# Expansion of an expert layer as three 16 bit products, one TensorE signal a tile

**Profiler page.** How to read it: one execution, slowest core, us unless ns; L and a number is a source line. 1 busy time by engine, 2 the same in 40 slices (tenths; PEclk the granted TensorE clock), 3 DMA queues, 4 the chain that set the end, 5 groups by cost and what they waited for, 6 DMA issues and landing times.

```text
span 293.4 us, 7546 instructions
## 1 busy us (share of the span) xinstructions
PE 237.7 (81%) x1867; PEld 214.1 (73%) x1868; DVE 179.8 (61%) x961; ACT 180.7 (62%) x536; POOL 177.1 (60%) x296
## 2 busy tenths in 40 slices
PE   2898988999979628999999999999999999940000
PEld 2566866787758528999999999999999999930000
DVE  0037577778785773658733343565696698867763
ACT  2266657677456539769696464655556896847063
POOL 8200038688888888888888888888666556570000
PEclk9999999999969977999999999999999999995555
DMA  4899102212213244232249976753998495312405
GB/s 137 223 331 278 42 9 83 66 48 81 82 48 95 60 127 124 74 81 75 65 132 271 266 213 195 211 180 109 328 337 259 137 323 179 102 46 90 126 0 143
DMA packets 44770, 42.38 MB, mean 144 GB/s; under 512 B 5408, under 2 KB 33488, under 8 KB 44736
## 3 DMA queue, kind: packets, MB, share of 16 engines
q1 hardware_dynamic: 40416, 33.10, 38.8%
q0 software_dynamic: 4320, 8.92, 8.8%
HBM read 27.89 MB, written 12.01 MB: 136 GB/s over the span
## 4 chain that ended last, share of the span: by engine, by line
PE 55%; DVE 23%; ACT 8%; issue 6%; DVEq 5%; DMA 1%; SPq 0%; ACTq 0%
PE bank L531 18%; PE bank L520 17%; PE bank L391 6%; PE bank L418 3%; DVE sum_stats L1018 3%; DVEq L1004 3%; PE bank L505 2%; ACT rows L595 2%; PE bank L377 2%; DVE pair L1010 2%; ACT pair L675 2%; PE bank L382 2%; DVE negmax L728 1%; PE bank L528 1%; DVE sum_moments L1021 1%
## 5 line engine op out<-in xcount | busy, mean ns | idle before, releaser
L665 ACT ACTIVATE h<-bank,b_cols 128x128 f32<-128x128 f32 x284 | 81.3, 371 | 41.2 <-PE bank L520 40.3
L1144 POOL DMA_INDIRECT returned<-x,slot_back x71 | 72.2, 1016 | 33.3 <-POOL pause_out L1130 16.8
L531 PE MATMUL bank<-w_all,h 128*128 x568 | 79.3, 282 | 0.0
L520 PE MATMUL bank<-slot_xT,w_now 128*128 128x128 f32 x568 | 76.6, 279 | 0.0
L1137 POOL DMA_INDIRECT slots<-rows,slot_of x64 | 63.4, 990 | 17.8 <-POOL pause_out L1130 17.8
L520 PEld LDWEIGHTS bank<-slot_xT,w_now 128*128 128x128 f32 x568 | 70.7, 196 | 0.1
L531 PEld LDWEIGHTS bank<-w_all,h 128*128 128x128 f32 x568 | 69.0, 192 | 1.0
L1130 POOL MEMSET pause_out<- 1x200 f32 x131 | 33.4, 255 | 33.9 <-DVE rows L846 33.8
L980 DVE TENSOR_SCALAR x<-bank,slot_gate 128x128 f32<-128x128 f32 x71 | 24.6, 347 | 27.1 <-PE bank L531 26.9
L675 ACT ACTIVATE pair<-pair,sum_shift,sum_rstd 128x128 f32<-128x128 f32 x62 | 25.6, 490 | 16.2 <-DVE sum_shift L993 16.2
L728 DVE TENSOR_REDUCE negmax<-bank 128x1 f32<-128x128 f32 (+3 forms) x32 | 14.8, 488 | 20.0 <-PE bank L392 19.1
(11 more groups left out here) (153 smaller groups left out, 310.3 us busy)
## 6 DMA issues: line engine op xcount, KB each, us to landing
w_now<-in_L_ffn_w_dram SPq DMA_DIRECT2D x47, 256.0 KB, 3.2
slot_x<-slots SPq DMA_DIRECT2D x71, 65.0 KB, 2.1
w_all<-in_L_ffn_w_dram SPq DMA_DIRECT2D x16, 256.0 KB, 5.4
pair<-returned SPq DMA_DIRECT2D x16, 256.0 KB, 3.2
x<-n_L_attn_embeddings_dram SPq DMA_DIRECT2D x8, 256.0 KB, 4.2
rows<-rows SPq DMA_DIRECT2D x8, 256.0 KB, 2.7
returned<-x,slot_back POOLq DMA_INDIRECT x71, 3.1
slots<-rows,slot_of POOLq DMA_INDIRECT x64, 2.3
```

Of the source, the lines that this page charges most:

```text
L520: m = nc.tensor.matmul(o, w1_now[:, s, cols], slot_xT[:, s % RING, :], start=True, stop=True)
L531: m = nc.tensor.matmul(o, h[:, s % RING, c * P:(c + 1) * P], w2_c, start=False, stop=(c == FC - 1))
L665: m = nc.scalar.activation(h[:, s % RING, cols], psH[s][:, cols], ACT.Gelu, bias=b1_cols[:, c:][:, bass.ds(first, 1)])
L1144: g_.indirect_dma_start(returned, bass.IndirectOffsetOnAxis(ap=slot_back[:, j:j + 1], axis=0), y[:, j % Y_RING, :], None).then_inc(y_retur ...
```

**Old kernel.**

| what | value |
|---|---|
| time, median of 3 | 296.78 us (296.03 to 298.47) |
| profiled execution, its own time | 295.19 us |
| its span | 293.4 us |
| mean granted TensorE clock | 0.926 |
| TensorE matmul busy | 237.7 us (81%) |
| ScalarE busy | 180.7 us (62%) |
| VectorE busy | 179.8 us (61%) |
| GpSimd busy | 177.1 us (60%) |

**Reference program.**

```python
x = layernorm(x + softmax(mask((x @ W_Q) @ (x @ W_K).T / sqrt(128))) @ (x @ W_V))
logits = (x @ gate_w + gate_b) / 0.9              # 8 experts
p = softmax(logits masked to its two largest)
h = gelu(x @ w1[e] + b1[e])                       # w1: 8 x 128 x 512, erf gelu
ffn = sum over the two experts of p[e] * (h @ w2[e] + b2[e])   # w2: 8 x 512 x 128
out = layernorm(x + layernorm(ffn) * ln_g + ln_b)
```

**Modification.** w1 is loaded once (into the space of a later buffer), and each expert's weights, times 64, are split beside attention into two float16 halves: ScalarE writes the high half, VectorE the rest. A tile's w1 (both halves, 256 KB) is copied inside SBUF by DMA for all 71 tiles. The transposed rows are split likewise, ScalarE copying the high half and VectorE subtracting it for the low one. The expansion is high x high + high x low + low x high, twelve float16 matmuls into the same PSUM banks, and the gelu scales by 1/64. Transposes run three tiles ahead in place of two, contraction lags four tiles in place of three and comes after the expansion, and TensorE gives one signal after it (`step_done`) that the gelu, the row copies and the weighing all wait for. The first three row copies move up into the last step of attention's normalisation, and the units of the final layer norm begin two tiles later.

```diff
-LAG = 3
+LAG = 4
 W1_LAG = 3
-AHEAD = 2
+AHEAD = 3
...
-BSCALE = 64.0
+BSCALE, WSCALE = 64.0, 64.0
...
-        w1_all = sb("w1_all", [P, E, F])
+
+        w1_halves = sb("w1_halves", [P, E, 2, F], F16)
...
-        w1_now = sb("w1_now", [P, UNROLL, F])
+        w1_now = sb("w1_now", [P, UNROLL, 2, F], F16)
...
-        slot_xT = sb("slot_xT", [P, RING, P])
+        slot_gate = sb("slot_gate", [P, 2 * UNROLL])
+        slot_xT = sb("slot_xT", [P, RING, 2, P], F16)
...
+        w1_whole = pair[:, 0, :, :].rearrange("p (e a) d -> p e (a d)", e=E)
+        W1_PARTS = ((0, 1, 2), (3, 4, 5), (6, 7))
...
-        psT, psH, psY = (A0, O), (S01, S2, S3, S01, S2, S3, S01, S2), (T0, T1)
+
+
+        ps_of_step = (A0, O, T0, T1)
+        psH_first, psH = (S2, S3, S01, S2, S3, S01, S2, S3), (S01, S2, S3, A1)
+
+        def psT(s):
+            return ps_of_step[(s - AHEAD) % 4][:, 0:P]
+
+        def psY(s):
+            return ps_of_step[(s + LAG) % 4][:, P:P + D]
...
-        LOAD_AT = {b: WHOLE[0] + 11 + b for b in range(4)} | {b: WHOLE[1] + 7 + b for b in (4, 5)}
+        LOAD_AT = {b: WHOLE[0] + 14 + b for b in range(4)} | {b: WHOLE[1] + 10 + b for b in (4, 5)}
         LN_B_AT = WHOLE[0] - 3
-        HEAD_AT, TAIL_AT, UNITS_A_TILE = 47, 57, 2
-        NORM_AT = ((0, 0, 55), (0, 1, 67))
+        HEAD_AT, TAIL_AT, UNITS_A_TILE = 49, 59, 2
+        NORM_AT = ((0, 0, 57), (0, 1, 69))
...
-                sp.wait_ge(h_psum, j - UNROLL + 1)
-                sp.dma_start(w1_now[:, j % UNROLL, :], w1[bass.ds(e, 1)].rearrange("a p f -> (a p) f")).then_inc(w1_loaded[j % UNROLL], 16)
+                if j >= UNROLL:
+                    sp.wait_ge(step_done, j - UNROLL + 1)
+                sp.dma_start(w1_now[:, j % UNROLL, :, :].rearrange("p k f -> p (k f)"),
+                             w1_halves[:, bass.ds(e, 1), :, :].rearrange("p a k f -> p (a k f)")).then_inc(w1_loaded[j % UNROLL], 16)
...
+            for k, experts in enumerate(W1_PARTS):
+                for e in experts:
+                    sp.dma_start(w1_whole[:, e, :], w1[e]).then_inc(w1_arrived[k], 16)
...
+            sp.wait_ge(w1_split, E)
+            for j, e in enumerate(tile_experts(0, UNROLL - W1_LAG)):
+                load_w1(j, e)
...
             def transpose_slots(i, s):
+
                 pe.wait_ge(slot_loaded[s], i * 16 + 16)
-                if not isinstance(i, int) or i or s > 1:
-                    pe.wait_ge(slotT_ready, i * UNROLL + (s - 1))
-                nc.tensor.transpose(psT[s % 2][:, 0:P], slot_x[:, s, 0:D], ident[:]).then_inc(slotT_psum, 1)
+                if not isinstance(i, int) or i * UNROLL + s - AHEAD >= LAG + 4:
+                    pe.wait_ge(y_ready, i * UNROLL + (s - AHEAD - LAG - 3))
+                return nc.tensor.transpose(psT(s), slot_x[:, s, 0:D], ident[:])
...
-            def expand(i, s, late):
+            def expand(i, s):
                 pe.wait_ge(slotT_ready, i * UNROLL + (s + 1))
-                if late:
-                    pe.wait_ge(w1_loaded[s], (i - BOUND) * 16 + 16)
-                else:
-                    pe.wait_ge(w1_ready, i * UNROLL + (s + 1))
-                if not isinstance(i, int) or i or s > 1:
-                    pe.wait_ge(h_ready, i * UNROLL + (s - 1))
+                pe.wait_ge(w1_loaded[s], i * 16 + 16)
+                first = isinstance(i, int) and i == 0
+                if not first or s > 2:
+                    pe.wait_ge(h_ready, i * UNROLL + (s - 2))
+                bank_ = psH_first[s] if first else psH[s % 4]
+                x_high, x_low = slot_xT[:, s % RING, 0, :], slot_xT[:, s % RING, 1, :]
                 for c in range(FC):
-                    o, cols = psH[s][:, c * P:(c + 1) * P], slice(c * P, (c + 1) * P)
-                    m = nc.tensor.matmul(o, w1_now[:, s, cols], slot_xT[:, s % RING, :], start=True, stop=True)
-                m.then_inc(h_psum, 1)
+                    o, cols = bank_[:, c * P:(c + 1) * P], slice(c * P, (c + 1) * P)
+                    nc.tensor.matmul(o, w1_now[:, s, 0, cols], x_high, start=True, stop=False)
+                    nc.tensor.matmul(o, w1_now[:, s, 0, cols], x_low, start=False, stop=False)
+                    m = nc.tensor.matmul(o, w1_now[:, s, 1, cols], x_high, start=False, stop=True)
+                return m
...
                         transpose_slots(i + 1, s + AHEAD - UNROLL)
+                    if not first and s == 3:
+                        pe.wait_ge(route_read, B)
+                    m = expand(i, s)
                     if not first or s >= LAG:
-                        contract(i * UNROLL + s - LAG, (s - LAG) % UNROLL, e[s])
-                    expand(i, s, late)
+                        m = contract(i * UNROLL + s - LAG, (s - LAG) % UNROLL, e[s])
+                    m.then_inc(step_done, 1)
...
+            HIGH_AT = {0: 0, 2: 1, 3: 2}
+
+            def high_halves(k):
+                act.wait_ge(w1_arrived[k], 16 * len(W1_PARTS[k]))
+                for e in W1_PARTS[k]:
+                    nc.scalar.activation(w1_halves[:, e, 0, :], w1_whole[:, e, :], ACT.Copy, scale=WSCALE).then_inc(w1_high, 1)
...
+                if b in HIGH_AT:
+                    high_halves(HIGH_AT[b])
...
-            def take_w1(s, e):
-                nc.scalar.activation(w1_now[:, s % UNROLL, :], w1_all[:, bass.ds(e, 1), :].rearrange("p a f -> p (a f)"),
-                                     ACT.Copy).then_inc(w1_ready, 1)
+            def high_x(j, s):
+                if isinstance(j, int) and j < AHEAD:
+                    act.wait_ge(first_psum, j + 1)
+                else:
+                    act.wait_ge(step_done, j - (AHEAD - 1))
+                nc.scalar.activation(slot_xT[:, s % RING, 0, :], psT(s), ACT.Copy).then_inc(high_ready, 1)
 
             def gelu(j, s, first):
-                act.wait_ge(h_psum, j + 1)
+                act.wait_ge(step_done, j + 1)
+                bank_ = psH_first[s] if isinstance(j, int) and j < UNROLL else psH[s % 4]
                 for c in range(FC):
                     cols = slice(c * P, (c + 1) * P)
-                    m = nc.scalar.activation(h[:, s % RING, cols], psH[s][:, cols], ACT.Gelu,
-                                             bias=b1_cols[:, c:][:, bass.ds(first, 1)])
+                    m = nc.scalar.activation(h[:, s % RING, cols], bank_[:, cols], ACT.Gelu,
+                                             bias=b1_cols[:, c:][:, bass.ds(first, 1)], scale=1.0 / WSCALE)
                 m.then_inc(h_ready, 1)
...
-                    if not late and s + AHEAD < n:
-                        take_w1(s + AHEAD, e[s + AHEAD])
+                    if not last or s + AHEAD < LAST:
+                        high_x(i * UNROLL + s + AHEAD, s + AHEAD)
                     gelu(i * UNROLL + s, s, act.snap(e[s] * FC))
-                    if first and s == 1:
+                    if first and s == 0:
+                        normalise_x(B - 1)
...
+            def copy_slots(j, s):
+                if isinstance(j, int) and j < AHEAD:
+                    dve.wait_ge(first_psum, j + 1)
+                else:
+                    dve.wait_ge(step_done, j - (AHEAD - 1))
+                vec.tensor_copy(slot_back[:, bass.ds(j, 1)], slot_x[:, s % UNROLL, BACK:ROW])
+                vec.tensor_copy(slot_gate[:, j % (2 * UNROLL):j % (2 * UNROLL) + 1], slot_x[:, s % UNROLL, GATE:BACK]).then_inc(slot_read, 1)
+                dve.wait_ge(high_ready, j + 1)
+                vec.tensor_tensor(slot_xT[:, s % RING, 1, :], psT(s), slot_xT[:, s % RING, 0, :], ALU.subtract).then_inc(slotT_ready, 1)
...
+                if copies:
+                    for s in range(AHEAD):
+                        copy_slots(s, s)
...
+            LOW_AT = {0: (0, 1, 2), 1: (3, 4), 2: (5,), 3: (6, 7)}
+
+            def low_half(e):
+                dve.wait_ge(w1_high, e + 1)
+                vec.scalar_tensor_tensor(out=w1_halves[:, e, 1, :], in0=w1_whole[:, e, :], scalar=WSCALE, in1=w1_halves[:, e, 0, :],
+                                         op0=ALU.mult, op1=ALU.subtract).then_inc(w1_split, 1)
...
-                dve.wait_ge(y_psum, i * UNROLL + (s + 1))
+                dve.wait_ge(step_done, i * UNROLL + (s + LAG + 1))
                 j = i * UNROLL + s
                 if j >= Y_RING:
                     dve.wait_ge(y_returned[j % Y_RING], 16 * (j // Y_RING))
-                vec.tensor_scalar(y[:, j % Y_RING, :], psY[s % 2][:, 0:D], slot_gate[:, s:s + 1], None, ALU.mult).then_inc(y_ready, 1)
+                vec.tensor_scalar(y[:, j % Y_RING, :], psY(s), slot_gate[:, j % (2 * UNROLL):j % (2 * UNROLL) + 1], None, ALU.mult).then_inc(y_ready, 1)
```

More of the change, by code:

```diff
@@ L147, in moe_block @@
         RING = 4
-        w1_now = sb("w1_now", [P, UNROLL, F])
+        w1_now = sb("w1_now", [P, UNROLL, 2, F], F16)
         slot_x = sb("slot_x", [P, UNROLL, ROW])
         slot_back = sb("slot_back", [P, J], U32)
-        slot_gate = sb("slot_gate", [P, UNROLL])
-        slot_xT = sb("slot_xT", [P, RING, P])
```

(100 more changed lines are left out.)

**Forecast.** The prediction took TensorE to set the tiles' pace until about tile 47, then VectorE and ScalarE. Its terms, -8 - 2.5 + 2 + 2 + 1 = -5.5 us, gave 291 us, with a range of 284 to 298 us.

**After the run.** The edit saved 0.76% of the run time.

| what | before | after |
|---|---|---|
| time, median of 31 | 295.41 us | 293.75 us |
| ratio, 95% interval | | 0.9924 (0.9904 to 0.9944) |
| span of the profiled execution | 293.4 us | 291.4 us |
| mean granted TensorE clock | 0.926 | 0.899 |

The account below looks back on a forecast made before the run.

Parts of the forecast that it names:

- Twelve float16 products take 0.72 us and a tile about 1.82 us: Expansion on TensorE: twelve products at 0.06 us replace about 0.9 us, so a tile falls from 2.00 to 1.82 us.
- 46 tiles at 0.18 us give 8 us: Expert tiles where TensorE sets the pace, all but the last 24: each gains 0.18 us, 8 us in all.
- GpSimd waited only 14.5 us in all: GpSimd's waits for weighed tiles over the run: the tiles can't come much more than 14.5 us earlier.
- Moved copies let the tiles begin about 2.5 us earlier: Start of the tiles: TensorE waited 4.6 us for first row copies behind VectorE's normalisation; moving them up gains 2.5 us.
- The late tiles gain nothing and lose 2 us: Last 24 tiles, VectorE and ScalarE nearly full and given more work: no gain and 2 us of loss.
- strongest way to the slower side: Late tiles: single signal raises the period to 2.4 us, 24 tiles lose 8 to 10 us; slower by over 1%: 0.15.
- The splitting of w1 costs 2 us: Beside attention: splitting takes some 5 us each on ScalarE and VectorE, mostly in their gaps; counted as 2 us.
- The four units left behind the last tile cost 1 us: End of kernel: norm units begun two tiles later leave four more on VectorE behind the last tile; counted as 1 us.

**Why the prediction was right in its direction and too large in its size.**

The prediction was 291 us, 5.5 us under its base; measured are 293.75 us, 0.76% or 2.2 us. It lies in the range of 284 to 298 us, but the likeliest class was named as faster by over 1% (0.65), and it came out under 1% (0.2). That the direction is right is luck in part: of what was gained in the tiles VectorE's final norm had nothing at 250.8 us, and the 2.2 us arise in the last few tiles, to which the sum gave no gain.

**Main cause of the outcome: the tiles became faster, but the rows of the first half aren't returned any earlier, since GpSimd's queue of indirect DMAs runs back to back, mostly at 1.50 us each, until about 200 us.** SyncE, which fetches every tile's rows and weights in order, waits for the returned rows in between, and so TensorE's lead is spent on waiting for its own rows. Tile 38, the last of the first half, weighed and returned in the kernel before, and then SyncE's first load of returned rows, before and after (SPq is SyncE's queue):

```profile
196.78 0.35 DVE L980 TENSOR_SCALAR x<-bank,slot_gate 128x128 f32<-128x128 f32 x1 [0.59 <-PE bank L531]
...
199.18 1.40 POOL L1144 DMA_INDIRECT returned<-x,slot_back  x1 [0.28 <-DVE x L980]
...
202.21 0.81 SPq L283 DMA_DIRECT2D pair<-returned  x2
...
203.44 0.82 SPq L298 DMA_DIRECT2D pair<-returned  x2
```

In the kernel after the tile is weighed 1.5 us earlier, at 195.24 us, and returned 1.7 us later, at 200.84. Counted from GpSimd's second indirect DMA it is returned 155.8 us later in the kernel before, 157.7 us in the kernel after and 156.3 us where TensorE has a quarter less to do a tile: it follows GpSimd and not TensorE. Of the 1.9 us that the kernel after is behind, 1.2 are a second dispatch that took 2.2 us on GpSimd in place of 0.97 (at 132.62 and 135.37 us, before the change only one, at 138.40); why is open.

With eight of the twelve products of the expansion left out, tile 38 was weighed at 188.9 us in place of 195.2, returned at 200.5 in place of 200.8, TensorE's waits for rows grew from 4.5 to 14.7 us, and the time stayed (ratio to the kernel before 0.9905 in place of 0.9924). With GpSimd's pause cut from 200 elements to 8 SyncE's wait of 6.6 us for returned rows went to 0.3, and the time fell by another 1.4%, to 289.16 us, while the same cut in the kernel before did nothing (0.9983).

The steps of the prediction:

- *Twelve float16 products take 0.72 us and a tile about 1.82 us.* Right: 0.67 and 1.78 us, where a tile took 2.00. The Trainium skill has a float32 product as four passes of the array ("FP8 and Floating Point Precision", TensorE Precision Notes). The traces agree: a float32 product of the expansion cost about 0.22 us and a float16 one 0.056 us, so that sixteen passes became twelve.
- *46 tiles at 0.18 us give 8 us.* This is the term that failed. From tile 25 to tile 38 the weighing went from 26.97 to 23.78 us, 0.25 us a tile, so the gain is real where the tiles flow. Against the kernel before, the weighing of a tile stood 1.8 us ahead at tile 0, 2.5 us behind at tile 17, 3.6 us ahead at tile 48 and 0.2 us ahead at tile 53. What took the lead away is two waits for rows, at 147.7 us (3.5 us) and at 213 us (0.95 us, with 0.8 us more for weights), and TensorE's clock behind each. Only the second comes from SyncE's wait for returned rows; with the short pause it goes and the first stays. The prediction had noted that GpSimd waited only 14.5 us in all, and took this for room of that size. It was room at the end: in the timeline it went back to back up to 199 us but for a fraction of a microsecond, and nearly all of the 14.5 us lay behind that.
- *The queue of SyncE* didn't occur in the prediction. It serves its entries in the program's order, and the first wait comes from that alone: the eight padding stores with what stands around them fill 140.95 to 148.78 us, and rows wanted at 156.1 us before the change were now wanted at 147.7 us. With the table made earlier and the rows of the first such tile fetched ahead of the padding stores, which took away the half clock behind this wait, the time stayed as it was while GpSimd's queue stood (ratio 0.9923).
- *Moved copies let the tiles begin about 2.5 us earlier.* The step was right and its worth was not: from the first transpose of rows to the first expansion it is 2.35 us in place of 5.23, so 2.9 us. But the first tiles then ran at half clock in two stretches (0.53 and 0.51 of full speed at 105 to 110 and 115 to 120 us), and tile 0 was weighed 1.8 us earlier and tile 2 0.4 us later than before, in an execution whose attention had ended 2.2 us earlier. So this gain was gone before the tiles ran evenly.
- *The late tiles gain nothing and lose 2 us.* The first half was right for the eight tiles in which it can be read, the second not. Eight tiles of the last third run at VectorE's and ScalarE's pace. The timeline of VectorE, one operation of the norm that comes every two tiles, in the kernel before:

```profile
234.76 0.69 DVE L1010 TENSOR_TENSOR pair<-pair,lng 128x512 f32<-128x512 f32 x1
238.87 0.69 DVE L1010 TENSOR_TENSOR pair<-pair,lng 128x512 f32<-128x512 f32 x1
```

in the kernel after:

```profile
235.13 0.69 DVE L1060 TENSOR_TENSOR pair<-pair,lng 128x512 f32<-128x512 f32 x1
239.23 0.69 DVE L1060 TENSOR_TENSOR pair<-pair,lng 128x512 f32<-128x512 f32 x1
```

and with eight of the twelve products left out:

```profile
236.38 0.69 DVE L1058 TENSOR_TENSOR pair<-pair,lng 128x512 f32<-128x512 f32 x1
240.49 0.69 DVE L1058 TENSOR_TENSOR pair<-pair,lng 128x512 f32<-128x512 f32 x1
```

  Two tiles take 4.1 us in all three. At 235 us the kernel after is 0.4 us behind the kernel before. The single signal a tile, by which the prediction had its strongest way to the slower side (a period of 2.4 us and 299 us in all), cost nothing there.
- *The splitting of w1 costs 2 us.* Not seen: the work is as large as estimated (5.0 us on ScalarE and 5.5 on VectorE), but the first transpose of rows ran at 102.5 us after and 104.7 us before, and between 102.5 and 105.9 us in all eight profiles, so a cost of 2 us would also be hard to see.
- *The four units left behind the last tile cost 1 us.* They are there, and take 2.5 us:

```profile
256.33 0.38 DVE L1071 BATCH_NORM_AGGREGATE sum_moments<-sum_stats 128x2 f32<-128x6 f32 x4
256.78 0.69 DVE L1065 TENSOR_TENSOR pair<-pair 128x512 f32<-128x512 f32 x1
257.55 0.87 DVE L1068 BATCH_NORM_STATS2 sum_stats<-pair 128x6 f32<-128x128 f32 x4
258.49 0.38 DVE L1071 BATCH_NORM_AGGREGATE sum_moments<-sum_stats 128x2 f32<-128x6 f32 x4
```

  What follows them took the same time as before (32.4 and 32.3 us to the end). As work that VectorE had to do in any case they cost nothing of their own that the timelines show; no run tried it.

Where the 2 us do come from, the timelines show. In the kernel before, VectorE had to wait at its last tile for TensorE, and the chain that ended last runs through that:

```profile
259.48 1.15 PE L531 MATMUL bank<-w_all,h 128*128 x8
...
260.68 0.35 DVE L980 TENSOR_SCALAR x<-bank,slot_gate 128x128 f32<-128x128 f32 x1 [1.22 <-PE bank L531]
261.12 0.17 DVE L987 TENSOR_SCALAR sum_var<-sum_moments 128x12 f32<-128x12 f32 x1
```

In the kernel after the last four tiles were ready together, and the norm went on without a wait:

```profile
255.12 1.11 DVE L1030 TENSOR_SCALAR x<-bank,slot_gate 128x128 f32<-128x128 f32 x4
...
258.95 0.17 DVE L1037 TENSOR_SCALAR sum_var<-sum_moments 128x12 f32<-128x12 f32 x1
```

The last tile was weighed 4.8 us earlier and what follows the four units began 2.2 us earlier, and that is the whole difference of the spans (2.0 us) and about the measured 2.2 us. At 250.8 us the same addition of the norm had still run level in both kernels:

```profile
250.76 0.69 DVE L1015 TENSOR_TENSOR pair<-pair 128x512 f32<-128x512 f32 x1
...
250.87 0.69 DVE L1065 TENSOR_TENSOR pair<-pair 128x512 f32<-128x512 f32 x1
```

From there the kernel before had the wait of 1.22 us, one more tile to weigh and the row copies of two more tiles. The kernel after transposes one tile further ahead and begins the norm two tiles later; how much of the 2.2 us is owed to that and how much to the shorter products is not shown. The reading rests on the two timelines; no run tried it alone. What sets the end once GpSimd's queue is faster stays open: beginning the norm two tiles earlier moved the time by 0.2 us, within the noise.

**What to carry to other kernels.**

A queue that runs without a gap in the stretch where the gain is to arise is a bound, however large its idle time is over the whole run: look at where an engine's idle time lies before counting it as room. For a unit that serves its work in order, as SyncE does here, ask for each entry when it is wanted and when it can be issued; a faster consumer turned a fetch that was issued 5.3 us before it was wanted into a wait of 3.5 us. And a cheap test of "is this engine still what counts" is to leave part of its work out: here eight of twelve products, a quarter of TensorE's time a tile, and the kernel's time didn't move.

**What the runs showed of the hardware.**

- TensorE's clock: after the 3.5 us of idleness at 147.7 us the granted clock of the next 10 us was 0.66, some of it at 1.2 GHz, and in the hole at 211 to 219 us it was 0.83. At the start of the tiles the twelve products went at 0.107 us each, later at 0.056 us. The Trainium skill has 106.7 and 55.6 ns for these two levels at 128 columns ("TensorE: Matmul & The Clock Gate", Wait — 56ns, not 53.3ns?); the traces agree. With the wait cut to pieces of at most 1.6 us the clock stayed at 1.00 in the same stretch.
- SyncE's load of eight experts' numbers into registers took 0.53 us in the median before the change (0.52 to 1.10 us) and 1.92 us after it (0.54 to 2.37 us), though it reads as many numbers. Since the lag went from three tiles to four, its first number lies elsewhere in the table; whether that is the reason wasn't tried. It stands in the queue ahead of the rows in both holes, with 1.82 and 1.76 us.
- GpSimd's issue of an indirect DMA took 0.97 us, but up to 1.47 us where VectorE added two SBUF operands of 128x512 beside it (at 190.67 and 192.68 us in the kernel before; 1.25 to 1.39 us for four of them after the change). The Trainium skill names such contention ("GPSIMD Engine Reference", 1. Specifications); the traces agree as far as these few go.
